# Second attention unrolled, its relative values in column halves, its key rows filled a step later, first attention's outputs two pairs late

**Profile.** One profiled execution on the slowest core, in us unless ns is written; L12 is line 12 of the kernel. 1 busy time (PEld: TensorE's weight loads), 2 busy tenths in 40 slices (PEclk: granted clock), 3 DMA queues, 4 the chain that ended last, 5 costly groups with the idle time before them and its releaser, 6 DMA issues. The chain is left out here.

```text
span 1856.3 us, 38958 instructions
## 1 busy us (share of the span) xinstructions
PE 1681.9 (91%) x13272; PEld 1301.4 (70%) x13272; DVE 921.0 (50%) x3198; ACT 763.5 (41%) x2111; POOL 296.7 (16%) x375
## 2 busy tenths in 40 slices
PE   3698999999999999999789999859989989898896
PEld 3466878888888888888655566537777777677775
DVE  4322554545454545454522222247667667666674
ACT  1232222222222222222222322257767677776773
POOL 1001020101010101010060000012223222232222
PEclk9899999999999999999889999979999999999998
DMA  1200930000000000000043332167877777777785
GB/s 46 61 0 8 88 84 7 7 7 8 4 10 1 11 0 11 0 11 1 7 142 103 102 102 92 51 201 225 234 210 216 208 225 217 208 208 202 222 224 156
DMA packets 230822, 181.82 MB, mean 98 GB/s; under 512 B 82591, under 2 KB 219641, under 8 KB 230640
## 3 DMA queue, kind: packets, MB, share of 16 engines
q1 hardware_dynamic: 225266, 167.14, 34.2%
q0 software_dynamic: 5376, 12.44, 2.2%
HBM read 103.60 MB, written 75.78 MB: 97 GB/s over the span
## 5 line engine op out<-in xcount | busy, mean ns | idle before, releaser
L757 DVE TENSOR_TENSOR a0MT<-a0ps_M,mask 128x384 f32<-128x384 f32 x256 | 142.6, 558 | 258.0 <-PE a0ps_M L606 258.0
L1574 DVE CUSTOM_DVE_ANT_0 a1Pm<-a1ps_S,a1Sb 128x256 f32<-128x256 f32 x512 | 196.0, 420 | 147.2 <-issue 143.4
L1512 ACT ACTIVATE a1Pm<-a1Pm,a1nmx 128x256 f32<-128x256 f32 x512 | 254.5, 502 | 0.2
L701 ACT ACTIVATE a0qk<-a0ps_qk 128x512 f32<-128x512 f32 x128 | 76.4, 597 | 423.6 <-PE a0ps_qk L582 384.1
L1507 ACT ACTIVATE a1Rt<-a1ps_R 128x384 f32<-128x384 f32 x264 | 128.9, 488 | 174.3 <-PE a1ps_R L1382 162.5
L1401 PE MATMUL a1ps_T<-ident,a1Pm 128*128 128x128 f32 x1024 | 163.5, 284 | 0.0
L604 PE MATMUL a0ps_M<-a0AT 128*128 128x256 f32 x512 | 154.0, 383 | 0.0
L752 DVE TENSOR_TENSOR a0AT<-a0ps_A,mask 128x384 f32<-128x384 f32 x256 | 130.8, 552 | 38.4 <-PE a0ps_A L591 36.4
L1143 DVE TENSOR_TENSOR f1hid<-f1ge,f1ps_b 128x512 f32<-128x512 f32 x80 | 55.0, 688 | 191.0 <-PE f1ps_b L1076 182.4
L582 PE MATMUL a0ps_qk<-xnT_all,a0w_in 128*128 (+1 forms) x512 | 145.6, 407 | 1.4 <-PEq L310 1.4
L1391 PE MATMUL a1ps_S<-a1stk 72*128 72x256 bf16 x512 | 104.5, 287 | 23.2 <-issue 23.2
(11 more groups left out here) (240 smaller groups left out, 3061.1 us busy)
## 6 DMA issues: line engine op xcount, KB each, us to landing
skew<-a1Rt SPq DMA_DIRECT2D x132, 384.0 KB, 3.6
a1Sb<-skew SPq DMA_DIRECT2D x131, 384.0 KB, 4.8
a1stk<-parts SPq DMA_DIRECT2D x51, 192.0 KB
a1stk<-parts SPq DMA_DIRECT2D x153, 64.0 KB
parts<-a1prt SPq DMA_DIRECT2D x18, 384.0 KB, 4.7
f1w<-in_L_ffn_w_kernel SPq DMA_DIRECT2D x16, 344.0 KB
f1w<-in_L_ffn_w_kernel SPq DMA_DIRECT2D x16, 320.0 KB
f1wo<-in_L_ffn_wo_kernel SPq DMA_DIRECT2D x16, 320.0 KB
```

The lines of the kernel that those rows point to most:

```text
L757: nc.vector.tensor_tensor(MT[h][:, :], ps_M[h][:, 0:HB], mask[:, :], ALU.mult).then_inc(M_ready, 1)
L1512: nc.scalar.activation(Pm[:, place(h), :], Pm[:, place(h), :], ACT.Exp, bias=nmx[it][:, h:h + 1], scale=-1.0, accum_out=den[it][:, h:h + 1 ...
L1574: nc.vector.tensor_tensor_reduce(out=Pm[:, place(h), :], in0=ps_S[hp % 2][:, n, :], in1=bias_of(it, hp, n), scale=-1.0, scalar=3.0e38, op0 ...
```

**Old kernel.**

| what | value |
|---|---|
| time, median of 3 runs | 1857.75 us (1856.51 to 1859.38) |
| the profiled execution: its own time, its span | 1857.91 us, 1856.3 us |
| TensorE busy | 1681.9 us, 91% |
| VectorE, ScalarE, GpSimd busy | 50%, 41%, 16% |
| mean granted TensorE clock | 0.967 |
| first attention, 150 to 850 us: TensorE busy, clock | 690.54 of 700 us, 0.99 |
| 500 to 600 us within it: TensorE busy, clock | 100.00 of 100 us, 1.00 |
| second attention, from 1256 us: TensorE's wait "issue" ahead of the key scores (L1391) | 23.2 us in 6 waits, longest 4.2 |
| the same: wait ahead of L1382 for the stack's transfer | 1.6 us, once |

**Reference program.**

```python
x = x + attn0(norm(x)) + ffn0(norm(x))
x = x + attn1(norm(x)) + ffn1(norm(x))
# attn0: 16 heads of 64, linear attention of second order, causal, run here as matrix products:
#   A = mask * (k q^T), M = mask * (A^T-type product of A with itself), out = M^T v, then W_o
# attn1: 16 heads of 8, with clipped relative positions (R = 64)
score = einsum('bhqd,bhkd->bhqk', q, k) + einsum('bhqd,qkd->bhqk', q, pe_k)
attn  = softmax(score)
ctx   = einsum('bhqk,bhkd->bhqd', attn, v) + einsum('bhqk,qkd->bhqd', attn, pe_v)
y     = ctx @ W_out + b_out
```

**Change tried.** Five things change. The second attention's loop is written out in full on every engine. The relative values are computed for 8 queries at a time: a table's 64 columns go to one half of the output's partitions for the first key tile and another table's 64 columns to the other half for the second, with a table of zeros where only one key tile matters; `pick` narrows to 8 columns, and the existing `fold` sums the two halves. The stack's keys are fetched in a sequence's second step, its queries still in the first, with semaphores of their own; GpSimd's split waits for the earlier send of the parts alone, and the next send waits for both fills. In the first attention `outputs` (and its eviction) runs two pairs late, ahead of the projection, with two buffers for the values and the masked squares; the projection of a sequence and its addition move one pair later.

```diff
 class Attn1Front:
-        self.stacked = [self.sm["stacked0"], self.sm["stacked1"]]
+        self.queries_in = [self.sm["stacked0"], self.sm["stacked1"]]
+        self.keys_in = [self.sm["stacked_k0"], self.sm["stacked_k1"]]
...
-def stack(sp, front, parts, n, par, cs=range(PARTS)):
+def stack_queries(sp, front, parts, n, par, cs=range(PARTS)):
     sp.wait_ge(front.sm["parts_out"], (n + 1) * 16)
     for c in cs:
+        for k in range(PARTS):
+            sp.dma_start(front.stk[par][c * PARTS * HD + k:(c + 1) * PARTS * HD:PARTS, 0, :, :],
+                         q_rows[:, (k + c) % PARTS, 0, :, :]).then_inc(front.queries_in[par], 16)
+
+def stack_keys(sp, front, parts, n, par):
+    sp.wait_ge(front.sm["parts_out"], (n + 1) * 16)
+    for c in range(PARTS):
         rows = slice(c * PARTS * HD, (c + 1) * PARTS * HD)
+        sp.dma_start(front.stk[par][rows, 1, :, :], k_rows[:, 1, :, :]).then_inc(front.keys_in[par], 16)
...
 attn1_stage, steps:
-            for i in range(4):
-                step(0, i)
-            with eng.Fori(1, B // 2) as r:
+            for r in range(B // 2):
                 for i in range(4):
                     step(r, i)
...
 attn1_stage, rel_values (GI = 16, GH1 = 8):
-                        for q, (t, jt) in enumerate(use):
-                            ins = nc.tensor.matmul(ps_X[k % 2][:, n, :, :], tabs[:, t, :], PT[it][:, jt, :, ig * GI:(ig + 1) * GI],
-                                                   start=(q == 0), stop=(q == len(use) - 1))
+                        if len(use) == 1:
+                            use.append((len(TABLES), use[0][1]))
+                        for w in range(2):
+                            at = ig * GI + w * GH1
+                            for half, (t, jt) in enumerate(use):
+                                c = (1 - w) * (P // 2)
+                                rows = slice(half * (P // 2), (half + 1) * (P // 2))
+                                ins = nc.tensor.matmul(ps_X[k % 2][rows, 2 * n + w, :, :], tabs[:, t, c:c + P // 2],
+                                                       PT[it][:, jt, :, at:at + GH1], start=True, stop=True)
...
 attn1_stage, TensorE step:
+                        if it == 0 and hp == 0:
+                            pe.wait_ge(keys_in[par], (r + 1) * KSTACK)
                         key_scores(s, it, par, hp)
                         if it == 1 and hp == 0:
-                            pe.wait_ge(stacked[npar], (r + 1 + (1 if i == 3 else 0)) * STACK)
+                            pe.wait_ge(queries_in[npar], (r + 1 + (1 if i == 3 else 0)) * QSTACK)
...
 attn1_stage, DMA queue's step:
                     def fill(c):
                         if it == 0:
-                            stack(sp, front, parts, r * 2 + par + 1, 1 - par, (c,))
+                            stack_queries(sp, front, parts, r * 2 + par + 1, 1 - par, (c,))
+                        elif c == 0:
+                            stack_keys(sp, front, parts, r * 2 + par + 1, 1 - par)
...
                     if it == 1:
+                        sp.wait_ge(queries_in[1 - par], (r + 1 + par) * QSTACK)
+                        sp.wait_ge(keys_in[1 - par], (r + 1 + par) * KSTACK)
                         send_parts(sp, front, parts, r * 2 + par + 2)
...
 attn0_stage, TensorE batch:
                         scores(b, p)
+                        if behind or p > 1:
+                            outputs(b * PAIRS + p - 2, p % 2)
                         if p < PAIRS - 1:
                             project_qk(b, p + 1)
...
-                        if behind or p > 0:
-                            outputs(b * PAIRS + p - 1)
                         values(b, p, bb)
                         squares(b, p)
```

More of the change, by code:

```diff
@@ L432, in attn0_stage @@
         qk = m.sb("a0qk", [P, 2, T])
-        vv = m.sb("a0v", [P, 2, P])
+        vv = [m.sb(f"a0v{i}", [P, 2, P]) for i in range(2)]
         AT = [m.sb(f"a0AT{i}", [P, HB]) for i in range(2)]
-        MT = [m.sb(f"a0MT{i}", [P, HB]) for i in range(2)]
+        MT = [[m.sb(f"a0MT{i}{h}", [P, HB]) for h in range(2)] for i in range(2)]
         oT = m.sb("a0oT", [P, PAIRS, T])
@@ L465, in attn0_stage @@
         rvd = m.sb("t1rvd", [1, TAB, HD])
+        wide = m.sb("t1wide", [P, GI])
         pool_taker = m.sb("a0pool_taker", [P, 2 * NG])
@@ L560, in _ @@
                                             ALU.subtract).then_inc(pool_made, 1)
-                nc.gpsimd.memset(pick[:, :], 1.0).then_inc(pool_made, 1)
+                nc.gpsimd.memset(wide[:, :], 1.0).then_inc(pool_made, 1)
                 pool.wait_ge(pool_made, 3)
-                nc.gpsimd.affine_select(out=pick[:, :], in_=pick[:, :], compare_op=ALU.is_ge, fill=0.0,
+                nc.gpsimd.affine_select(out=wide[:, :], in_=wide[:, :], compare_op=ALU.is_ge, fill=0.0,
                                         base=-(GI - 1) * HD, pattern=[[HD, GI]], channel_multiplier=1).then_inc(pool_made, 1)
                 pool.wait_ge(pool_made, 4)
-                nc.gpsimd.affine_select(out=pick[:, :], in_=pick[:, :], compare_op=ALU.is_ge, fill=0.0,
+                nc.gpsimd.affine_select(out=wide[:, :], in_=wide[:, :], compare_op=ALU.is_ge, fill=0.0,
                                         base=GI * HD - 1, pattern=[[-HD, GI]], channel_multiplier=-1).then_inc(pool_made, 1)
+                pool.wait_ge(pool_made, 5)
+                nc.gpsimd.tensor_tensor(pick[:, :], wide[:, 0:GH1], wide[:, GH1:GI], ALU.add).then_inc(pool_made, 1)
+                nc.gpsimd.memset(tabs[:, len(TABLES), :], 0.0).then_inc(pool_made, 1)
                 pool.wait_ge(zeroed, 16 * CLEARS)
@@ L575, in _ @@
                         scatter_group(b // 2 - 1, 0)
-                pool.wait_ge(pool_made, 5)
+                pool.wait_ge(pool_made, 7)
             @block.tensor
@@ L595, in values @@
                     pe.wait_ge(xb_ready, b + 1)
+                    if p > 0 or not isinstance(b, int) or b > 0:
+                        pe.wait_ge(v_ready, b * PAIRS + p)
                     for j in range(2):
@@ L603, in squares @@
                         pe.wait_ge(A_ready, (b * PAIRS + p) * 2 + h + 1)
+                        if p > 0 or not isinstance(b, int) or b > 0:
+                            pe.wait_ge(M_ready, (b * PAIRS + p - 1) * 2 + h + 1)
                         nc.tensor.matmul(ps_M[h][:, 0:T], AT[h][:, 0:P], AT[h][:, 0:T], start=True, stop=True)
@@ L607, in squares, with outputs @@
                                          start=False, stop=True).then_inc(M_done, 1)
-                def outputs(n):
+                def outputs(n, i):
                     pe.wait_ge(o_ready, n + 1)
@@ L615, in outputs @@
                         pe.wait_ge(M_ready, n * 2 + h + 1)
-                        nc.tensor.matmul(ps_o[r, 0:T], vv[:, 0, r], MT[h][:, 0:T], start=True, stop=False)
+                        nc.tensor.matmul(ps_o[r, 0:T], vv[i][:, 0, r], MT[i][h][:, 0:T], start=True, stop=False)
                     for h, r in enumerate(rows):
-                        ins = nc.tensor.matmul(ps_o[r, P:T], vv[:, 1, r], MT[h][:, T:HB], start=False, stop=True)
+                        ins = nc.tensor.matmul(ps_o[r, P:T], vv[i][:, 1, r], MT[i][h][:, T:HB], start=False, stop=True)
                     ins.then_inc(o_done, 1)
@@ L646, in positions @@
                     if k == 0:
+                        pe.wait_ge(y_added, B if isinstance(g, int) and g == NG - 1 else 2 * g + 3)
                         pe.wait_ge(gate_step, g * GSTEPS + GSTEPS)
@@ L666, in batch @@
                             project_qk(b + 1, 0)
-                        if behind and p == 1:
+                        if behind and p == 2:
                             project_out(b - 1)
@@ L686, in _ @@
                 groups(pe, batch)
-                outputs(B * PAIRS - 1)
+                outputs(B * PAIRS - 2, 0)
+                outputs(B * PAIRS - 1, 1)
                 project_out(LAST)
@@ L701, in keep_qk, with keep_v @@
                     nc.scalar.activation(qk[:, :, :], ps_qk[:, :, :], ACT.Copy).then_inc(qk_ready, 1)
-                def keep_v(n):
+                def keep_v(n, i):
                     act.wait_ge(v_done, n + 1)
-                    nc.scalar.activation(vv[:, :, :], ps_v[:, :, :], ACT.Copy).then_inc(v_ready, 1)
+                    nc.scalar.activation(vv[i][:, :, :], ps_v[:, :, :], ACT.Copy).then_inc(v_ready, 1)
                 def keep_o(n, p, b):
@@ L726, in batch @@
                             root(b - 1)
+                        if p > 1:
+                            keep_o(n + p - 2, p - 2, b)
+                        elif behind:
+                            keep_o(n + p - 2, PAIRS + p - 2, b - 1)
                         if p < PAIRS - 1 or not isinstance(b, int) or b < LAST:
@@ L730, in batch @@
                             keep_xT(b - 1, 1 - bb)
[L731 to L735, removed]
+                        keep_v(n + p, p % 2)
                 keep_qk(0)
                 groups(act, batch)
```

(56 more changed lines are left out.)

**After the run.** Run time went down by 4.5%.

The kernel became faster: 1773.68 us (1769.45 to 1781.37, 4 runs) against 1857.89 us (1856.51 to 1859.38, 4 runs), a ratio of 0.9551 (95% interval 0.9518 to 0.9585), 84 us less. The profiled execution spans 1772.1 us. The forecast was 1783 us, between 1757 and 1810.

What follows compares the result with a forecast made beforehand. TensorE was taken to bound both changed stages. Loop 44 us, relative values 38 and later keys and outputs 3 make 85, less 10 for new waits: 1857.75 - 75 = about 1783 us, range 1757 to 1810.

Steps and rivals of the forecast that it cites:

- the later keys remove little: Second attention's stack fetches: later keys remove one wait of 1.6 us; priced with the later outputs at 3 us together.
- the loop's edge costs a hole and a slow clock: Second attention's loop: TensorE stands still 4.00 us, slow clock loses some 3.4 more; six times, about 44 us.
- neighbouring column halves overlap: Relative values: 64 overlapping instructions at 0.06 to 0.08 us replace 24 at 0.216; 1.2 us a step, 38 us.
- The allowance of 10 us: Taken off the sum: shorter steps bring DMA and ScalarE towards 0.9 busy, with new waits on single buffers.
- later outputs bring almost nothing: First attention: TensorE is already full there, so later outputs bring almost nothing; 3 us together with the later keys.
- The rival: Relative values: halves do not overlap, 0.108 us an instruction, 54 us more against the loop's 44; about 1868 us; slower 0.04.

**Why the forecast total held and its parts did not.**

The measured 84 us are 60 us of the second attention and 26 us of the first, less 2 elsewhere. The forecast had 75 us, nearly all in the second. Two errors of opposite sign met, and that the total came within 10 us is in part luck: the first attention brought 26 us where almost nothing was expected, the second 14 us less than the 74 forecast for it.

**The main cause, in the second attention, is that TensorE's work and its holes shrank and that at the same time the fetches of the next sequence's queries got out of the way.** The 60 us are 47 us less busy time of TensorE (555.9 to 508.9 us) and 13 us less idle time (51.9 to 38.6). With the keys fetched early again, and all the rest of the change in place, the kernel took 1819.81 us, 47 us more, and the stage was only 10 us shorter than before the change (597.5 against 607.8 us): TensorE waited 53.3 us for the stack's transfers, once a sequence, where it waits 14.0 us with the change, and ran its same instructions 17.5 us slower, at a granted clock of 0.94 in place of 0.98. The loop and the values would hardly have paid without it.

**That the later keys remove little was wrong.** The forecast took the wait for the stack as it stood in the old trace, 1.6 us once from 1256 us on (4.8 us over the whole stage), and priced this part and the later outputs at 3 us together. A sequence took 38.0 us before (607.8 us for 16), 37.3 with the keys early and all the rest changed, and 34.2 after: the round of sending the parts and fetching them back just fitted the old length and no longer fitted the new one. With three fetches of keys ahead of the queries it was 4.4 us longer in the sequences looked at (18.6 against 14.2 us from the sending to the last query fetch), and it became the limit (47 us are 2.9 us for each of 16 sequences). The failing step is that a wait was read at the old pace and summed with changes that set a new one.

**That the loop's edge costs a hole and a slow clock was right.** With the loop put back on the four compute engines the kernel took 1802.78 us, 30 us more; six holes returned, 28.2 us in all, up to 5.3 us long. The forecast was 44 us. The slow clock is in the trace again (0.85 us for four transposes right after a hole, 13 us over the stage), but ScalarE and the transfers catch up in a hole, and TensorE's other waits were 11 us shorter with the loop.

**That neighbouring column halves overlap was right, and so was their price.** Sixteen instructions take 1.02 us, 0.064 us each, where 0.06 to 0.08 was read from the four-instruction runs of the first attention; 4.1 us a step against 4.0 forecast. The value was not: with the old form put back the kernel took 1792.49 us, 20 us more, against the 38 us forecast. A call with a single key tile, which now multiplies by a table of zeros in its other half, went from 1.98 to 2.14 us between its transposes and the next scores (1664.13 to 1666.11 before, 1409.69 to 1411.83 after), and only the call with two tiles gained, from 2.84 us (1669.73 to 1672.57) to the same 2.14. With two calls of each kind that is 1.1 us a step, 35 us. Of the other 15, 8 show as longer waits (42.0 against 33.7 us for ScalarE, VectorE and the stack together), the 14.0 us for the stack among them, which the old form does not have. The remaining 7 stand in the busy time, which differs by 28 us and not by 35, at a granted clock of 0.98 against 0.99 with the old form; without the query fetches, and so without most waits for the stack, the same instructions were busy 5 us less. Both 7 and 8 are no larger than the uncertainty of the 20.

**The allowance of 10 us held for the new waits and left out the clock.** Idle time of TensorE other than the loop's holes rose from 28.7 to 38.6 us, 10 us, as allowed. What was not priced is that the instructions behind such waits run slower, some 7 us by the paragraph above. The waits were foreseen (transfers and ScalarE getting close to full: DMA share 0.82 to 0.88, ScalarE 79 to 83 of 100 us). But they stayed at 10 us only because the keys came later (with the keys early TensorE was idle 71.1 us in the stage): the forecast's sum rested on the part that it priced at next to nothing.

**That later outputs bring almost nothing, since TensorE is full, was wrong by 26 us.** In the first attention TensorE's busy share is 100.00 of 100 us before and after, and yet a pair went from 5.12 to 4.92 us: the share says that some instruction is in flight, not that the array streams. With the outputs still two pairs late but back between projection and values the kernel took 1794.22 us, and a pair 5.12 us; with the outputs ahead of the scores it took 1777.47 us and a pair 4.93. So the place is the gain and the lag only allows it. With the outputs beside the scores, the other product that uses a half of the array, the projection holds TensorE 0.97 us in place of 1.06 and the values 0.44 in place of 0.55: 0.2 us x 128 pairs = 26 us. The Trainium skill, "TensorEngine Tiling (Array Packing)", section "Key Properties", says that changing the tiling mode drains TensorE. The trace agrees that such a change costs time, and shows that the next product's weights are then not loaded ahead (846.33 us for the load and the first product of the values behind the outputs, 822.24 and 822.45 behind the projection). It does not say how the changes are to be counted. Between whole and half there are four a pair before and two after, 0.1 us each; with scores (row halves) to outputs (column halves) as a change too there are four and three, 0.2 us for the one that is gone. Weights are not loaded ahead there either, which speaks for the second count, but no run tells the two apart.

**The rival did not come about.** It had the halves running one after the other, at 0.108 us an instruction; they ran at 0.064.

The parts don't add: taken back one at a time they are worth 30, 20, 47 and 26 us, 123 together, where the whole is 84. Three of them relieve the same stage, in which TensorE's own work and the round of transfers lie close to each other. What the later keys alone would do to the old kernel was not run; its trace shows 4.8 us of waits for the stack's transfers.

**What to carry to other kernels.**

When a change shortens a step, price every round trip that has to fit into it at the new length: a transfer that the longer step hid can become its limit. Price with each wait what the lower clock behind it costs. On TensorE, put products that use a half of the array next to each other and look at the time from start to start, because a full busy share does not show what the changes of shape cost. And don't sum parts that act on one stage: what one removes the other may have hidden.

**What the runs showed of the hardware that was not expected.**

- A product on column halves of the array (float32) between two products on the whole array costs TensorE 0.2 us more than the same product beside one on row halves: the projection of four 256-column instructions holds it 1.06 us ahead of such a product and 0.97 ahead of a whole-array one, values of four 128-column instructions 0.55 us behind such a product and 0.44 behind a whole-array one. The engine counts as busy throughout.
- Two column halves alternating in a row of sixteen cost 0.064 us for 128 columns each, against 0.216 us for 256 columns on the whole array: a speed-up of 1.7 where 2 would be ideal.
- A loop's back edge left TensorE idle 4.3 to 5.3 us (28.2 us in six), even with the DMA queue's own code written out.
- Waits cost twice: with 53.3 us of waits for the stack in 16 pieces the same 7183 instructions were busy 526.4 us at a granted clock of 0.94, against 508.9 us at 0.98 with 14.0 us of them.
